# Transposes of the values and of the gate's products, each in two halves of the array's rows

### Which function is being tuned?

```python
def attn(x, w_qkv, w_proj, b_proj):
    qkv = (x @ w_qkv).reshape(b, s, 3, N_HEADS, HEAD_DIM)
    q, k, v = jnp.moveaxis(qkv, 2, 0)
    scores = jnp.einsum('bqhd,bkhd->bhqk', q, k) * SCALE
    attn = jax.nn.softmax(scores, axis=-1)
    out = jnp.einsum('bhqk,bkhd->bqhd', attn, v).reshape(b, s, d)
    return out @ w_proj + b_proj
x = layernorm(x + attn(x, ...))
logits = x @ Wg.T                       # (16384, 8): the gate
top_v, top_i = jax.lax.top_k(logits, 2)
...
x = layernorm(x + experts(x, top_v, top_i, W1, W2))
```

### What was edited?

The four rounds "turn" (the transpose of a group's attention output) and the round "logitT" (the transpose of the gate's products) join the rounds that work in halves: in place of one transpose with 128 rows there are two with 64 rows, one in each half of the array's rows, each writing a bank of its own. A "turn" has eight transposes of 64 rows for four of 128, and "logitT" four for two. ScalarE reads a "turn" in two copies, VectorE a "logitT" in two reductions. One iteration then takes 164 turns of the banks, before 159. Several rounds get other places: "xT" goes from chunk 0 to chunk 1, "turn2" and "peak0" move, "qk3" now comes before "qk2" in chunk 6, "qk2" moves within chunk 7, and "place" goes from chunk 11 to chunk 10.

```diff
-    [0, 1, 2, "pv", 3, "xT", "x1T"],
-    [0, 1, "pv", 2, 3],
+    [0, 1, 2, "pv", 3, "x1T"],
+    [0, "xT", 1, "pv", 2, 3],
     [0, "logit", "turn1", 1, 2, 3, "pv"],
     ["peak3", 0, 1, "qk0", 2, 3, "pv"],
     [0, 1, "qk1", 2, 3, "pv", "logitT"],
-    [0, 1, 2, "pv", 3, "peak0"],
-    [0, 1, 2, "turn2", "pv", 3],
-    [0, "qk2", 1, 2, 3, "pv"],
-    [0, 1, "qk3", 2, 3, "pv"],
+    [0, 1, 2, "pv", "peak0", 3],
+    ["turn2", 0, 1, 2, "qk3", 3, "pv"],
+    [0, 1, "qk2", 2, 3, "pv"],
+    [0, 1, 2, 3, "pv"],
     [0, 1, "v0", 2, 3, "pv"],
-    [0, 1, 2, "turn3", 3, "peak1", "pv"],
-    ["place", 0, 1, "oT", "pv", 2, 3],
+    [0, 1, "place", 2, "turn3", 3, "peak1", "pv"],
+    [0, 1, "oT", "pv", 2, 3],
     [0, "proj0", 1, 2, 3, "pv"],
...
-HALVED = ("xT", "x1T", "oT", "qk", "v")
+HALVED = ("xT", "x1T", "oT", "qk", "v", "turn", "logitT")
...
                 elif kind == "turn":
                     pe.wait_ge(s_pvout, (b + OFFSET[name]) * GROUPS + (n + 1))
-                    for t in range(TILES):
-                        last = pe.transpose(ps_m[:, t * P:(t + 1) * P], pv[:, t * P:(t + 1) * P], ident[:])
+                    last = turn_halves([pv[:, t * P:(t + 1) * P] for t in range(TILES)])
...
                     result_of("logit")
-                    for c in range(2):
-                        last = pe.transpose(ps_m[:, c * P:(c + 1) * P], logit_t[:, c * P:(c + 1) * P], ident[:])
+                    last = turn_halves([logit_t[:, c * P:(c + 1) * P] for c in range(2)])
...
                     elif kind == "turn":
-                        copy_out(pv_t[:], banks[0][:])
+                        for a in range(2):
+                            copy_out(pv_t[:].rearrange("p (t a r) -> p a t r", a=2, r=HALF)[:, a],
+                                     banks[a][:, 0:TILES * HALF].rearrange("p (t r) -> p t r", r=HALF))
...
-                    bank = it.bank(("round", ("logitT", 0)))
-                    halves = ps[bank][:, 0:2 * P].rearrange("p (t k e) -> p t e k", t=TILES, k=KT)
-                    dve.tensor_reduce(logit[:], halves[:, :, 0:EXPERTS, :], AX.X, ALU.add).then_inc(s_free[1], 1)
+                    for h in range(2):
+                        bank = it.bank(("round", ("logitT", h)))
+                        parts = ps[bank][:, 0:P].rearrange("p (c k e) -> p c e k", c=2, k=KT)
+                        dve.tensor_reduce(logit[:].rearrange("p (c h) e -> p h c e", h=2)[:, h], parts[:, :, 0:EXPERTS, :],
+                                          AX.X, ALU.add).then_inc(s_free[1], 1)
```

### What does the profiler show before the change?

How to read it: one execution, slowest core, us unless ns; L and a number is a source line. 1 busy time by engine, 2 the same in 40 slices (tenths; PEclk the granted TensorE clock), 3 DMA queues, 4 the chain that set the end, 5 groups by cost and what they waited for, 6 DMA issues and landing times. The chain is left out here.

```text
span 3453.7 us, 63606 instructions
## 1 busy us (share of the span) xinstructions
PE 3082.8 (89%) x21035; PEld 1975.3 (57%) x21035; DVE 2517.6 (73%) x5268; ACT 2218.0 (64%) x4280; POOL 1766.6 (51%) x2036
## 2 busy tenths in 40 slices
PE   7998998998999998998898995799999999999950
PEld 4444444444444444444444442688888888888850
DVE  7877777777777777777777774566666666666769
ACT  4876776776776776776777774456665655656640
POOL 4566566666666666665666644233333333333333
PEclk8998899998999998999899898899999999999985
DMA  3544444523323223323233231878777877778759
GB/s 117 160 150 140 137 150 135 153 76 90 86 73 95 81 75 85 89 77 84 78 84 88 79 81 58 164 156 162 155 153 153 158 157 158 158 159 156 159 140 331
DMA packets 412529, 435.23 MB, mean 126 GB/s; under 512 B 223016, under 2 KB 313520, under 8 KB 412208
## 3 DMA queue, kind: packets, MB, share of 16 engines
q1 hardware_dynamic: 356144, 346.36, 40.3%
q0 software_dynamic: 51168, 67.68, 9.2%
q10 hardware_dynamic: 4896, 17.17, 1.3%
HBM read 183.93 MB, written 146.15 MB: 96 GB/s over the span
## 5 line engine op out<-in xcount | busy, mean ns | idle before, releaser
L1084 DVE TENSOR_REDUCE peak<-ps 128x1 f32<-128x512 f32 x2048 | 1326.0, 682 | 366.2 <-PE ps L782 325.8
L894 ACT ACTIVATE probs<-ps 128x512 f32<-128x512 f32 x2048 | 1113.8, 617 | 367.4 <-PE ps L792 210.7
L1379 POOL DMA_INDIRECT x<-out,token x270 | 435.2, 1612 | 751.3 <-ACT out L1454 619.5
L782 PE MATMUL ps<-stack 48*128 48x512 f32 x2048 | 778.5, 460 | 43.3 <-DVE peak L1084 37.5
L792 PE MATMUL ps<-stack 50*128 50x512 f32 x2048 | 773.7, 466 | 31.6 <-DVE peak L1084 16.4
L1393 PE MATMUL ps_hid<-x_hi,stack 128*128 128x512 f32 (+1 forms) x2304 | 690.6, 383 | 43.9 <-DVE x_lo L1494 30.6
L782 PEld LDWEIGHTS ps<-stack 48*128 48x128 f32 x2048 | 356.8, 197 | 494.1 <-issue 318.0
L810 PE MATMUL ps_pv<-probs,v 128*17 128x512 f32 x4096 | 580.0, 640 | 1.2 <-ACT probs L894 1.1
L1393 PEld LDWEIGHTS ps_hid<-x_hi,stack 128*128 128x128 f32 x2304 | 421.5, 190 | 132.6 <-issue 45.6
L1393 PE MATMUL ps_hid<-x_lo,stack 128*128 128x512 f32 (+1 forms) x1152 | 440.6, 383 | 0.0
L1508 DVE TENSOR_TENSOR hid<-ps_hid,act_in 128x512 f32<-128x512 f32 (+1 forms) x288 | 188.0, 656 | 322.3 <-ACT act_in L1440 319.7
(11 more groups left out here) (185 smaller groups left out, 4592.4 us busy)
## 6 DMA issues: line engine op xcount, KB each, us to landing
stack<-qk_hi SPq DMA_DIRECT2D x1020, 64.0 KB, 2.2
expert_rows<-blank SPq DMA_DIRECT2D x81, 520.0 KB
probs<-in_L_ffn_W SPq DMA_DIRECT2D x144, 256.0 KB
probs<-in_L_ffn_W SPq DMA_DIRECT2D x72, 512.0 KB
raw_odd<-in_L_ffn_W SPq DMA_DIRECT2D x144, 256.0 KB
stack<-qk_lo SPq DMA_DIRECT2D x510, 64.0 KB, 2.2
quarters<-expert_rows SPq DMA_DIRECT2D x252, 128.0 KB
xs<-in_L_attn_x SPq DMA_DIRECT2D x32, 512.0 KB, 3.6
```

What stands on the lines that cost most here:

```text
L782: pe.matmul(ps[it.bank(("rows", n))][:], q_stack[s][part, h, t * P:(t + 1) * P], k_stack[s][part, h, :], start=True, stop=True).then_inc(s ...
L894: act.activation(probs[:, j % RING, :], ps[it.bank(("cols", s * UNITS + j))][:], ACT.Exp, scale=SCALE).then_inc(s_exp, 1)
L1084: dve.tensor_reduce(peak[s % 2][:, u:u + 1], ps[it.bank(("rows", n))][:], AX.X, ALU.max, negate=True).then_inc(s_max, 1)
L1379: pool.indirect_dma_start(x1_dram, bass.IndirectOffsetOnAxis(ap=token[n % 2][:, t:t + 1], axis=0), out[n % 2][:, t, :], None, bounds_check ...
```

### How long did it take before?

| what | value |
|---|---|
| median of 3 runs | 3463.42 us (3461.94 to 3468.14) |
| profiled execution, its own time | 3455.39 us |
| profiled execution, span | 3453.7 us |
| PE (TensorE matmul) busy | 3082.8 us, 89% |
| DVE (VectorE) busy | 2517.6 us, 73% |
| ACT (ScalarE) busy | 2218.0 us, 64% |
| POOL (GpSimd) busy | 1766.6 us, 51% |
| granted TensorE clock, mean | 0.925 |

### Did it help?

The kernel now needs 1.0% more time.

The changed kernel is slower: 3495.99 us (median of 10 runs, 3490.62 to 3507.86) beside 3463.09 us (10 runs, 3440.70 to 3479.30), a ratio of 1.0102 with a 95% interval of 1.0076 to 1.0129. The profiled execution took 3484.72 us, with a span of 3482.8 us, 29.1 us above the span before.

The account below looks back on a forecast made before the run. The prediction took TensorE to bound attention, the only part the change acts in. From 3463 us it took off 42 for shorter transposes and added 16 given back, making 3437 us, 8 times in 10 between 3400 and 3475.

Parts of the forecast that it names:

- TensorE sets the pace: In attention, from 600 to 1860 us, TensorE was taken as the limit, busy 1152.8 of 1260 us.
- The turns and logitT save 1.2 us an iteration on the path: TensorE in attention: four turns save 1.08 us an iteration, logitT about 0.14; about 42 us over 32 iterations.
- The second copy and the shorter ring give back 16 us: ScalarE's extra turn copies and five more turns of seven banks cost 0.5 us an iteration, 16 us in all.
- The new places are worth little either way, I count nothing: Moved rounds in attention: largest possible gain at x1T, 1.2 us idle TensorE before each round; counted as nothing.
- The way to the other side: TensorE waits for second banks at turns and logitT, losing some 2.5 us an iteration: 3505 us; slower by over 0.2%: 0.23.

### Why was the prediction wrong?

The prediction was 3437 us, between 3400 and 3475, with faster as the likeliest. The median is 3495.99 us, 1.0102 times that of before (1.0076 to 1.0129).

**The main cause.** An iteration handles one sequence in 16 chunks (0 to 15) of four pairs of score matmuls; a round is a piece of TensorE's other work, put between pairs. The new list of rounds takes the round qk3 out of chunk 8 of each iteration and puts it into chunk 6. With that round alone put back, the changed kernel takes 3456.7 us, the same as the kernel before on that chip (ratio 1.0010, 0.9982 to 1.0038). The kernel before with that round alone moved gets slower, 3538.32 us, 1.0195 times (1.0136 to 1.0253). The round is 1.38 us of TensorE. Moving it made chunks 5 to 7 longer by 0.73 us (10.67, and 9.94 with it put back) and chunks 8 and 9 shorter by only 0.06 us (6.96 and 7.02). Two waits for VectorE eat what should have come back. First, every matmul of a pair takes the next of seven PSUM banks in turn, and chunk 8 without a round has eight such matmuls in a row, so its last one waits until VectorE has taken the maximum from its first: it starts 0.06 us after that maximum's end in all 26 iterations looked at, and the chunk takes 2.69 us. With each maximum taken over half of the columns (417 ns in place of 683) it took 2.42 us, shorter by just one maximum's saving. Second, the round v0, in chunk 9, waits 0.5 us for a bank that VectorE hasn't read yet, and starts 0.10 us after that reading in all 26 iterations. The first wait is estimated at 0.45 us (the chunk's last two matmuls start 0.83 and 1.28 us into it, where they could start together), the second is 0.49 us by the trace; the remaining 0.4 us of the missing 1.32 wasn't followed up.

**"TensorE sets the pace" failed.** The prediction read that from TensorE being busy 1153 of 1260 us. That is a mean over chunks with different limits. In chunks 8 and 9 TensorE waits for VectorE; in chunk 5 "pv", the product with the values, waits for a copy of ScalarE, and starts 0.05 us after it in all 26 iterations. With these shorter maxima and nothing else changed, the changed kernel's iteration fell from 65.97 to 62.83 us, 1.45 us of it in chunk 1 and 1.02 in chunks 8 and 9, and the kernel to 3383.28 us (one execution). VectorE, busy 75% of the time, was worth 100 us (the changed kernel's profiled execution took 3484.72).

**"The turns and logitT save 1.2 us an iteration on the path" failed.** Turns are the rounds that transpose a group's attention output, and logitT transposes the gate's products. A turn went from 0.59 to 0.40 us where its length shows, and not to the 0.32 us that was forecast. logitT's chunk went from 3.89 to 3.67 us, but in the old places the next chunk, the one that waits for ScalarE's copy, grew by the same 0.22 us (2.58 to 2.80). Chunks 3 to 13 took 38.97 us with the halving and 38.65 without. The halving alone made the kernel slower, 3477.53 us or 1.0068 times (1.0034 to 1.0103), where this term and the next had forecast 26 us less.

**"The second copy and the shorter ring give back 16 us" was too small beside the old places.** The copies are as forecast, 407 ns for 256 columns. With the saving itself worth nothing in chunks 3 to 13, the halving alone cost 19 us by the medians, 0.68% by the ratio. With the round turn0 left whole it was 1.0013 times (0.9979 to 1.0046). turn0 stands in chunk 14, where TensorE waits longest, and a second bank there may keep it from getting ahead; the intervals overlap, so this stays open. Beside the new places no such cost shows: 1.0102 times with the halving and 1.0125 without.

**"The new places are worth little either way, I count nothing" was the step that cost most.** It put the term at nothing without asking what chunk 8 would take without its round. The new places alone, with whole transposes, took 3495.14 us, 1.0125 times (1.0075 to 1.0175), which is 37 us where the sum had none. The prediction looked only at the two rounds xT and x1T, of which xT moved away. That did help beside the halving: chunks 0 to 2 fell from 13.10 to 12.32 us, though with the old places and the halving they were at 12.52.

**The way to the other side named there** was TensorE waiting for second banks, five times an iteration, at 3505 us. The time came out near that, but by another way. The bank waited for is VectorE's, the halving is not needed for the loss, and the wait at v0 comes once an iteration.

**What makes v0 wait.** v0 is the round for the values that stands in chunk 9. Two small operations of VectorE on 16 columns fall into chunk 8; both write `peak_parts`. They take 0.16 to 0.2 us each when free. In the changed kernel the second, a subtraction, took 0.80 us in the mean of 26 iterations. In each of them it began inside GpSimd's qk_lo, a subtraction over 512 columns (1100.09 to 1101.37 us in one iteration), and ended with it (1101.40 there). With qk3 back it took 0.24 us. GpSimd splits qk2 and qk3 when their rounds are done, so moving a round also moved GpSimd's work against VectorE's. Without those 0.6 us the maximum that v0 waits for would have ended before TensorE came to v0, so by this estimate, which no run isolates, they are the whole of that wait. In the kernel before it is the other small operation, a cast, that stands beside GpSimd's work, with 0.73 us, and v0 doesn't wait for it: it starts 0.31 us after the maximum in question. A round in chunk 8 leaves VectorE the time. The Trainium skill, "SBUF — State Buffer", section "Who interferes with whom", states that a VectorE instruction with two SBUF inputs contends with a GpSimd instruction that reads SBUF, and that the port they share is an exclusive lock. By that rule the subtraction can't be done before qk_lo is, and this trace agrees: it ended 0.03 us after it in all 26 iterations.

### What carries over to other kernels?

Before work is moved out of a stretch, count what is left there against the ring of buffers. If the stretch then has more turns than the ring has buffers, the engine waits for the reading of what it has just written, and most of the time doesn't come back, while it is paid where the work goes. An engine 75% busy can set the pace in places behind a short ring, and shortening its instruction in one experiment tells it; compare the gain with the saving of one instruction before calling it the load of all. The name in a wait row is a guess where two semaphores are waited for: follow the buffer's last reader by its turn in the ring.

### What did the runs show of the hardware that was not expected?

A VectorE subtraction of 16 columns, 0.16 us when free, took up to 1.81 us beside GpSimd's 2.36 us addition on `xb`, and TensorE stood idle for it. The timelines of GpSimd, VectorE and TensorE in the changed kernel, chunks 0 and 1 (the kernel before has such a pair there too):

```profile
1003.10 2.36 POOL L652 TENSOR_TENSOR xb<-xs,bias 128x1024 f32<-128x1024 f32 x1
```

```profile
1003.68 1.81 DVE L1101 TENSOR_TENSOR peak_parts<-peak,peak_parts 128x16 fp32r<-128x16 f32 x1
1005.41 1.27 DVE L1086 TENSOR_REDUCE peak<-ps 128x1 f32<-128x512 f32 x2
```

```profile
1006.19 0.71 PE L693 MATMUL ps<-ident,xs 64*128 64x64 f32 x16 [1.89 <-ACT probs L894]
```

The subtraction ended 0.03 us after the addition, the maximum behind it at about 1006.1, and the round xT began 0.10 us later, after 1.89 us of idle TensorE. In 13 of 26 iterations the subtraction took 1.8 us in this way; in 12 others it was the cast on `peak_parts` that took 2.3 to 3.2 us. VectorE was not let in between two GpSimd operations that followed each other closely: in the next iteration the cast began at 1067.96 us inside GpSimd's addition on `v` (1067.62 to 1068.81), stayed through the one on `xb` (1068.78 to 1071.11), and ended at 1071.15. What the time would be with these kept apart was not tried.

Chunk 14 takes 3.1 to 3.2 us in the first two iterations of both kernels and 9.1 to 9.6 us in the mean later. From the third iteration on, GpSimd issues eight scatters of rows to the table around that time, and TensorE, VectorE and ScalarE all stand idle for some us. In one iteration of the changed kernel VectorE's instruction on y started at 1056.29 us, 5.12 us after the one before it had ended and 5.9 us after its matmuls' modelled end; GpSimd's last scatter had been issued by 1055.9 us.

```profile
1056.29 0.69 DVE L984 TENSOR_TENSOR y<-ps,xb 128x512 f32<-128x512 f32 x1 [5.12 <-remote]
```

That the scatters cause it was not tried. At some 6 us in each of 30 iterations, it is the largest difference between iterations that these traces show.
